# A message-passing kernel on one core: the node stage on 200 nodes in every second chunk, with other shares and shorter address loads

**Trace summary.** The page is one execution under the profiler, slowest core; times in us unless marked ns, Lnnn a source line. Parts: engine busy times, 40 slices in busy tenths (PEclk is TensorE's granted clock), DMA queues, the critical chain, the costliest instruction groups (busy, mean ns, idle before and its releaser), DMA issues.

```text
span 3443.9 us, 102491 instructions
## 1 busy us (share of the span) xinstructions
PE 2511.6 (73%) x14551; PEld 2419.1 (70%) x14551; DVE 2497.1 (73%) x26979; ACT 2865.0 (83%) x25084; POOL 2563.8 (74%) x2724
## 2 busy tenths in 40 slices
PE   4777777777777777777777777777777777777776
PEld 4777777776767767777767776767777777777776
DVE  6677777777777777777777777777777777777775
ACT  5788888888888888888888888888888888888885
POOL 6777777777777777777777777777777777777774
PEclk8555555555555555555555555555555555555555
DMA  7333333333333333333333333333333333333331
GB/s 191 64 67 70 77 68 67 67 76 71 67 67 68 76 70 67 67 67 74 74 67 68 67 73 74 67 67 67 77 70 67 68 67 76 72 67 67 69 78 31
DMA packets 193038, 247.57 MB, mean 72 GB/s; under 512 B 122402, under 2 KB 138644, under 8 KB 184228
## 3 DMA queue, kind: packets, MB, share of 16 engines
q1 hardware_dynamic: 104916, 150.76, 20.0%
q0 software_dynamic: 86912, 89.17, 12.4%
q10 hardware_dynamic: 528, 1.08, 0.1%
HBM read 230.44 MB, written 10.32 MB: 70 GB/s over the span
## 4 chain that ended last, share of the span: by engine, by line
DVE 35%; ACT 29%; issue 13%; PE 11%; DVEq 8%; ACTq 3%; DMA 1%; SPq 0%
ACT ps L649 23%; DVE ps L886 22%; DVEq L878 8%; PE ps L1121 5%; DVE Z L931 4%; DVE S L937 4%; PE ps L1107 3%; ACTq L644 3%; ACT E L656 3%; ACT ps L657 2%; DVE acc L905 1%; PE ps L1128 1%; DVE hot L920 1%; DVE cols L898 1%; DVE y L956 1%
## 5 line engine op out<-in xcount | busy, mean ns | idle before, releaser
L500 POOL DMA_INDIRECT G<-message_table,idx x2666 | 2515.3, 943 | 828.3 <-issue 785.1
L649 ACT COPY ps<-pairs 128x1 f32 x23224 | 2197.3, 152 | 463.4 <-issue 456.6
L886 DVE TENSOR_REDUCE ps<-pairs 128x1 f32 x23224 | 1498.7, 152 | 841.2 <-issue 839.4
L1121 PE MATMUL ps<-W_edge,ea 65*128 65x64 f32 x6250 | 1450.3, 419 | 0.9 <-DVE flag L998 0.5
L1107 PE MATMUL ps<-hot,S 128*65 128x32 f32 x6250 | 798.4, 295 | 868.0 <-DVE acc L905 827.5
L1107 PEld LDWEIGHTS ps<-hot,S 128*65 128x65 f32 x6250 | 734.3, 227 | 953.8 <-DVE S L937 936.8
L1121 PEld LDWEIGHTS ps<-W_edge,ea 65*128 65x128 f32 x6250 | 1402.4, 332 | 1.2 <-issue 0.6
L656 ACT ACTIVATE E<-Z,ln_alpha 128x320 f32<-128x320 f32 x625 | 348.8, 558 | 60.5 <-DVE Z L931 59.8
L931 DVE TENSOR_TENSOR Z<-G,ps 128x320 f32<-128x320 f32 x615 | 292.7, 476 | 19.9 <-PE ps L1128 17.5
L937 DVE SCALAR_TENSOR_TENSOR S<-E,ps 128x320 f32<-128x320 f32 x625 | 298.5, 478 | 9.1 <-ACT ps L657 9.1
L657 ACT ACTIVATE ps<-Z 128x320 f32<-128x320 f32 x625 | 261.2, 418 | 0.0
(11 more groups left out here) (109 smaller groups left out, 787.9 us busy)
## 6 DMA issues: line engine op xcount, KB each, us to landing
ea<-edge_t SPq DMA_DIRECT2D x125, 800.0 KB
G<-message_table SPq DMA_DIRECT2D x5904, 0.2 KB
G<-message_table,idx POOLq DMA_INDIRECT x2666
x_sb<-half_of SPq DMA_DIRECT2D x166, 84.0 KB
x_sb<-half_of SPq DMA_DIRECT2D x80, 116.0 KB
hx<-normed SPq DMA_DIRECT2D x125, 25.0 KB
hx<-x SPq DMA_DIRECT2D x125, 25.0 KB
out<-o_st SPq DMA_DIRECT2D x123, 25.0 KB
```

Of the source, the lines that this page charges most:

```text
L500: pool.indirect_dma_start(dst_rows, None, table, bass.IndirectOffsetOnAxis(idx[part][:, tile:tile + 1], 0)).then_inc(signal, 16)
L649: last = nc.scalar.copy(act_ps[:, k:k + 1], pairs[:, held_at(value, PAIRS_AT, NODES // 2)])
L886: last = nc.vector.tensor_reduce(out=dve_ps[par][:, k:k + 1], in_=pairs[:, held_at(value, PAIRS_AT, NODES // 2)], op=ALU.add, axis=AX.X)
L1121: last = mm(z_ps(slot)[:, t * D:(t + 1) * D], ea[par][0:D + 1, e0:e0 + TILE], W_edge[:, :], start=True, stop=not (offloaded and (q, t) in ...
```

**Old kernel.**

| what | value |
|---|---|
| median of 3 runs | 3445.43 us (3444.69 to 3448.49) |
| the profiled execution's own time | 3445.73 us |
| its span in the trace | 3443.9 us |
| PE busy | 2511.6 us (73%) |
| DVE busy | 2497.1 us (73%) |
| ACT busy | 2865.0 us (83%) |
| POOL busy | 2563.8 us (74%) |
| chain that ended last | DVE 35%, ACT 29%, issue 13%, PE 11%, DVEq 8%, ACTq 3% |
| DVE node instructions (seven groups, summed), 125 tiles | 186.6 us |
| granted TensorE clock | 0.51 of full speed |

**Task.**

```python
h = relu(layernorm(x))
row, col = src, dst                                   # dst is sorted
m = selu(concat([h[row], edge_attr]) @ W1a + b1a) @ W1b + b1b
summed = segment_sum(m, col, 12500)
counts = segment_sum(ones(400000), col, 12500)
mean = summed / maximum(counts, 1)[:, None]
g = concat([h, mean, u[0] for every node])
out = x + selu(g @ W2a + b2a) @ W2b + b2b
```

**Change tried.**

- The node stage runs in even chunks only. A tile has 200 nodes, two to a row (the first tile 100); there are 63 tiles in place of 125. The normalised rows are no longer stored to DRAM and read back: the matmul takes its columns from `pairs`, its sums from `acc` without a copy, and uses 128 x 128 block weights, with the bias in a matmul of its own. There is one transpose in place of two.
- On VectorE the counts and their reciprocal stand ahead of the columns of group 1, the output ahead of the columns of group 4, and each of them behind the first load of addresses of its group.
- Four tiles without a gather in 60 chunks (5, 7, ..., 123) in place of 40 (6, 9, ..., 123). SyncE fetches 56 rows per chunk in place of 48.
- VectorE copies 172 and 240 columns (of three and four tiles) in place of 168 and 232, ScalarE 156 and 216 in place of 168 and 232. Over the kernel this is 25,236 and 22,788 in place of 23,224 each.
- A turn's addresses are loaded in equal parts of up to 24 in place of parts of up to 32.

```diff
-NODE_Y = 128
+NODE_Y = 236
 LEFT_TILES = (((4, 4), (2, 4), (3, 4)), ((4, 4), (1, 4), (2, 4), (3, 4)))
-PLAN = [int(c >= 4 and c % 3 == 0) for c in range(CHUNKS)]
-ROWS = 48
+PLAN = [int(c % 2 == 1 and c > 4) for c in range(CHUNKS)]
+ROWS = 56
 COLS = [len(tiles) * TILE - ROWS for tiles in LEFT_TILES]
 COLS_MAX = max(COLS)
 LEFT = COLS_MAX + ROWS
-DVE_TURNS = ((40, 32, 32, 32, 32), (48, 44, 48, 44, 48))
-ACT_TURNS = ((40, 40, 36, 32, 20), (56, 52, 52, 44, 28))
+DVE_TURNS = ((40, 36, 32, 36, 32), (48, 48, 48, 48, 48))
+ACT_TURNS = ((36, 36, 32, 28, 20), (52, 48, 48, 40, 28))
+PART = 24
...
+PAIR_ROWS = 100
+FIRST_ROWS = 50
+NODE_TILES = 63
+TAIL = NODE_TILES - 1
 ROW_Q, ROW_T = LEFT_TILES[0][0]
-assert M * CHUNKS == NODES and M <= 128
+assert M * CHUNKS == NODES and 2 * (FIRST_ROWS + TAIL * PAIR_ROWS) == NODES and 2 * FIRST_ROWS == M
+
+
+def node_rows(k):
+    if k == 0:
+        return 0, FIRST_ROWS
+    return FIRST_ROWS + (k - 1) * PAIR_ROWS, PAIR_ROWS
...
         def runs(wanted):
 
...
+            n = len(wanted) // 4
+            parts = -(-len(wanted) // PART)
+            sizes = [4 * (n // parts + (j < n % parts)) for j in range(parts)]
+            return [(wanted[0] + sum(sizes[:j]), sizes[j]) for j in range(parts)]
...
+            def load_nodes(k):
+                r0, n = node_rows(k)
+                sp.dma_start(xn[0:n, k % 2, :], x_two[r0:r0 + n, :]).then_inc(xn_in[k % 2], 16)
+
+            def store_nodes(k):
+                r0, n = node_rows(k)
+                sp.dma_start(out_two[r0:r0 + n, :], o_st[0:n, k % 2, :]).then_inc(o_out[k % 2], 16)
...
-                if c >= 4:
-                    sp.wait_ge(nd.o, c - 2)
-                    store_nodes(c - 4)
-                load_nodes(c - 2, par, hx_in[par])
+                if par == 0:
+                    k = c // 2 - 1
+                    if k >= 1:
+                        sp.wait_ge(nd.o, k + 1)
+                        store_nodes(k - 1)
+                    load_nodes(k)
...
                     act.sem_inc(fill_step, 1)
-                    if c >= RAW:
-                        act.wait_ge(cols_ok, c - 1)
-                        act.sem_inc(fill_step, 1)
                 plan = PLAN[c + 1]
                 at = sum(ACT_TURNS[plan][:q])
                 for e0, n in runs(ACT_COLS[plan][at:at + ACT_TURNS[plan][q]]):
                     _, listed = nc.values_load_multi_w_load_instructions(
                         pair[par][0:1, e0:e0 + n], [mybir.EngineType.Activation], min_val=PAIRS_AT,
                         max_val=PAIRS_AT + 2 * NODES - 4, skip_runtime_bounds_check_because="made from src, which holds rows of x")
+                    if c >= RAW and q == 0 and e0 == ACT_COLS[plan][0]:
+                        act.wait_ge(cols_ok, c - 1)
...
             def chunk(c, par, fills=True):
-                m = c - 2
-                exp_relu(c, par, 0, fills=fills, later=True)
-                node_hT(m, nd)
-                if fills:
-                    fill(c, 1 - par, 0)
+                k = c // 2 - 1
+                rows = node_rows(k)[1]
+                exp_relu(c, par, 0, fills=fills)
                 exp_relu(c, par, 1, fills=fills)
                 exp_relu(c, par, 2, fills=fills, later=True)
-                node_exp(m, nd)
+                if par == 0:
+                    node_exp(k, nd, rows)
                 if fills:
                     fill(c, 1 - par, 2)
                 exp_relu(c, par, 3, fills=fills, later=True)
-                node_vT(m, nd)
+                if par == 0:
+                    node_vT(k, nd, rows)
                 if fills:
                     fill(c, 1 - par, 3)
-                exp_relu(c, par, 4, fills=fills, later=True)
-                if fills:
-                    fill(c, 1 - par, 4)
+                exp_relu(c, par, 4, fills=fills)
...
-            def fill(c, par, q):
+            def parts_of(c, q):
                 plan = PLAN[c + 1]
                 at = sum(DVE_TURNS[plan][:q])
...
+                return runs(DVE_COLS[plan][at:at + DVE_TURNS[plan][q]])
+
+            def addresses(par, e0, n):
+                _, listed = nc.values_load_multi_w_load_instructions(
+                    pair[par][0:1, e0:e0 + n], [mybir.EngineType.DVE], min_val=PAIRS_AT,
+                    max_val=PAIRS_AT + 2 * NODES - 4, skip_runtime_bounds_check_because="made from src, which holds rows of x")
+                return listed
+
+            def copy_columns(c, par, q, e0, listed, ends):
+                for e, value in zip(range(e0, e0 + len(listed)), listed):
+                    final = ends and e == e0 + len(listed) - 1
+                    if final and c * CG + q > 1 + RAW * CG - CG:
+
+                        dve.wait_ge(acc_ok, c * CG + (q - 1))
+                    last = nc.vector.tensor_reduce(out=dve_ps[par][:, e:e + 1], in_=pairs[:, held_at(value, PAIRS_AT, NODES // 2)],
+                                                   op=ALU.add, axis=AX.X)
...
-                if q == 0 and c >= RAW:
-                    choose_halves(c, par)
-                if fills:
-                    fill(c, 1 - par, q)
+
+            def message_out(c, par, q, first=False, fills=True):
+                slot = (par + q) % 2
...
+            def node_counts(k, w, own, rows):
+                dve.wait_ge(w.yz, k + 1)
+                nc.vector.tensor_scalar(rc[0:rows, 0, :], mean_of(rows)[:, :, D], 1.0, None, ALU.max).then_inc(own, 1)
+                dve.wait_ge(own, k * 3 + 1)
+                nc.vector.reciprocal(rc[0:rows, 1, :], rc[0:rows, 0, :]).then_inc(own, 1)
+
+            def node_mean(k, w, own, rows):
+                dve.wait_ge(own, k * 3 + 2)
+                nc.vector.tensor_tensor(y[0:rows, :].rearrange("r (b d) -> r b d", b=2), mean_of(rows)[:, :, 0:D],
+                                        rc[0:rows, 1, :].rearrange("r (b o) -> r b o", o=1).broadcast_to((rows, 2, D)), ALU.mult
+                                        ).then_inc(own, 1)
+
+            def node_first(k, w, own, rows):
+                dve.wait_ge(own, k * 3 + 3)
+                nc.vector.tensor_tensor(y[0:rows, :], y[0:rows, :], y_ps(rows), ALU.add).then_inc(w.y1, 1)
+
+            def node_s(k, w, rows):
+                dve.wait_ge(w.er, k + 1)
+                nc.vector.scalar_tensor_tensor(out=y[0:rows, :], in0=y_exp[0:rows, :], scalar=ALPHA, in1=y_relu_ps(rows),
                                                op0=ALU.min, op1=ALU.add).then_inc(w.v, 1)
 
...
+            def node_out(k, par, w, rows):
+                dve.wait_ge(w.o_ps, k + 1)
+                nc.vector.tensor_tensor(o_st[0:rows, par, :], o_ps(rows), xn[0:rows, par, :], ALU.add).then_inc(w.o, 1)
+
+            def free_output(k):
+                dve.wait_ge(o_out[k % 2], (k // 2 + 1) * 16)
+                dve.wait_ge(xn_in[k % 2], (k // 2 + 1) * 16)
+
+            def turn(c, par, q):
+
+                parts = parts_of(c, q)
+                for j, (e0, n) in enumerate(parts):
+                    listed = addresses(1 - par, e0, n)
+                    if j == 0:
+                        node_part(c, par, q)
+                    elif j == 1 and c >= RAW and par == 0 and q == 1:
+                        node_mean(c // 2 - 1, nd, loop_self, node_rows(c // 2 - 1)[1])
+                    copy_columns(c, 1 - par, q, e0, listed, ends=j == len(parts) - 1)
+                if c >= RAW and par == 0 and q == 1:
+                    node_first(c // 2 - 1, nd, loop_self, node_rows(c // 2 - 1)[1])
+
+            def node_part(c, par, q):
+
+                if c < RAW:
+                    return
+                if q == 0:
+                    choose_halves(c, par)
+                if par == 0:
+                    k = c // 2 - 1
+                    rows = node_rows(k)[1]
+                    if q == 1:
+                        node_counts(k, nd, loop_self, rows)
+                    elif q == 3:
+                        node_s(k, nd, rows)
+                    elif q == 4:
+                        free_output(k)
+                        node_out(k, k % 2, nd, rows)
+
+            def chunk(c, par, fills=True):
+                for q in range(CG):
+                    message_sum(c, par, q, fills=fills)
+                    if fills:
+                        turn(c, par, q)
+                    else:
+                        node_part(c, par, q)
+                        if par == 0 and q == 1:
+                            node_mean(c // 2 - 1, nd, loop_self, node_rows(c // 2 - 1)[1])
+                            node_first(c // 2 - 1, nd, loop_self, node_rows(c // 2 - 1)[1])
+                    message_out(c, par, q, fills=fills)
...
+            def node_linear(k, w, rows, held, sums, summed):
+
+                pe.wait_ge(w.o, k + 1)
+                mm(y_ps(rows), held, W_h[:, :], start=True, stop=False)
+                mm(y_ps(rows), ones[:, 0:rows], b_h[:, :], start=False, stop=True)
+                pe.wait_ge(*summed)
+                for b in range(2):
```

(175 more changed lines are left out.)

134 lines of the change are left out of this document (35 added, 99 removed).

**After the run.** Change in run time: +5.2%.

| | before | changed |
|---|---|---|
| median | 3446.66 us (3444.69 to 3448.49, 4 runs) | 3627.61 us (3623.41 to 3629.11, 4 runs) |
| ratio | 1 | 1.0523, 95% interval 1.0506 to 1.054 |
| span in the trace | 3443.9 us | 3625.1 us |
| DVE busy | 2497.1 us (73%) | 2562.1 us (71%) |
| ACT busy | 2865.0 us (83%) | 2785.1 us (77%) |

The kernel became 5.2% slower. A correction to the list of the change ahead of the prediction: the three-tile turns sum to 176 columns on VectorE and 152 on ScalarE (not 172 and 156), so VectorE copies 25,488 columns, 2,264 more than before, and ScalarE 22,536. In the changed kernel L895 is the column copy on VectorE (L886 before), L905 and L908 the column choice, L941 the sum into Z, L956 the counts, L962 the mean, L977 the node output.

What follows compares the result with a forecast made beforehand. VectorE's terms were to net some 100 us less, leaving GpSimd as the limit; 20 gathers fewer (25 us) and most of its 32.6 us of waits would bring the time to 3397 us, range 3374 to 3434.

Steps and rivals of the forecast that it cites:

- What bounds the kernel: Whole kernel: VectorE arrives last by about one per cent, GpSimd right behind; after the change GpSimd becomes the limit, 3397 us.
- The new waits for TensorE: On VectorE, counts and output ahead of the columns: perhaps 2 us in every second chunk, 120 us more.
- The gaps for the address loads: On VectorE ahead of the columns, 839 us in all: loads of 16 to 24 should take off 200 to 350 us.
- The columns: On VectorE: 2,012 more column copies at 64.5 ns, about 130 us more.
- The node work: On VectorE: 186.6 us of work done 63 times in place of 125 on wider rows, about 90 us less.
- ScalarE and SyncE: ScalarE copies 436 columns fewer, 41 us less; SyncE's 56 rows take 19.4 us, inside a chunk of 27.2 us.
- The prediction's own way to slower: On VectorE: second loads and new waits stay exposed while 130 us of columns are paid, near 3500 us; chance of slower 0.08.

**Why the prediction was wrong.**

The main cause of the loss is the new order on VectorE: in every second chunk the counts and the output of the node stage stand ahead of column copies that do not need them, and wait there for TensorE's node products. In the trace VectorE is idle for 178.8 + 135.1 = 313.9 us at these two places, against 5.9 us before. With only these instructions put back behind the columns, and all else as changed, the kernel took 3406.7 us in place of 3627.6 us, 1.1% less than the kernel before.

- **What bounds the kernel.** The prediction said that VectorE arrives last and GpSimd stands right behind it. This held for the kernel before: with nothing but smaller address loads there, VectorE waited 103.5 us for gathers and the time fell by only 15 us, to 3432.0 us. That GpSimd becomes the limit did not hold in the changed kernel, where it waited 254.6 us for VectorE. With the order put back these waits went to 26.2 us and the time came to 3406.7 us, near the 3397 us that the prediction had named for a kernel held by GpSimd.
- **The new waits for TensorE: the step that failed.** The prediction saw them and put the two together at 2 us in every second chunk, 120 us, with no row for the size. They took 2.9 us for the counts and about 2.1 us for the output in each of some 63 tiles, 314 us. The wait for the counts holds two things in a row on TensorE: the one-hot sum of the group before (1.27 us), which starts only as VectorE reaches its own message sum Z, and then all the node products, now with a bias matmul and two matmuls for the mean (1722.81 to 1725.07 us, 2.3 us).
- **The gaps for the address loads: mis-sized.** The prediction expected 200 to 350 us less. Measured were 170 us less, counting the gaps that the new order put in front of the column choice (94.1 us) and the mean (57.7 us). With the smaller loads alone in the kernel before, 146 us of gaps went, and the same column copies, in shorter runs, took 39 us longer, for which the prediction had nothing. The prediction had counted one gap for each turn (the columns of one group) and so treated the second load of a turn as nearly free; it costs a gap of about 0.45 to 0.56 us for 16 addresses and 0.95 us for 24.
- **The columns: mis-sized.** The prediction counted 2,012 more columns at 64.5 ns, 130 us. There are 2,264, and copying takes 170 us more: 146 us for them at that price, the rest from the shorter runs. With their address loads a column is nearer 95 ns: moving 1,476 columns from VectorE to ScalarE took 141 us off the time. With the new shares, rows and loads alone, the old node stage kept, the kernel took 3488.6 us, 1.3% more than before.
- **The node work: right.** The prediction expected 90 us less on VectorE, and its node groups fell from 186.6 to 92.5 us.
- **ScalarE and SyncE: near, and without effect.** ScalarE's copies fell by 47 us (41 were forecast), which is partly luck: 688 columns fewer were copied, not the 436 that the prediction counted. It waited 515 us for VectorE instead. SyncE's 56 rows took 20.8 us in the chunk shown, inside a chunk.

So a net of about 100 us less on VectorE was forecast, and VectorE's parts came to 214 us more; the span grew by 181 us. The prediction's own way to slower, new waits and second loads left exposed while the columns are paid, is what happened, but with larger waits than it had counted: it had put this near 3500 us.

That uneven chunks are the main cause is ruled out. With the four-tile chunks moved to the other parity, chunks took 28.8 and 27.5 us in place of 33.6 and 23.3 us, and the kernel still took 3606.2 us.

VectorE worked in strict order in every stretch shown: copies that needed nothing from TensorE stood 2.91 us behind the counts. A load of 16 addresses took 1.10 us and left 0.45 us idle, so VectorE's copies covered 0.65 us of it, about ten of them at 65 ns. The Trainium skill, page "TensorE: Matmul & The Clock Gate", section "Architectural detail: the array is 16× 32×32, not 1× 128×128", calls VectorE's queue a strict FIFO of 8 instructions; the trace agrees with the order. On the depth, an estimate from that page of the Trainium skill: 8 copies at 65 ns would cover 0.52 us of a load, somewhat less than the 0.65 us. No run here measures the depth by itself.

**What to carry to other kernels.**

An instruction that waits for another engine belongs behind independent work on an in-order engine, even where it is short: here it was 0.16 us of counting that cost 2.9 us of standing. When work is moved forward on the engine that sets the pace, add up what its producer must still do at that moment, the queued work ahead included. And price added work with the loads that feed it: a column was 65 ns by its busy time and about 95 ns in the time of the kernel.

**What the runs showed of the hardware.**

- Address loads took 1.10 us for 16 addresses, 1.60 us for 24 and 2.10 us for 32, some 62 ns for each further address (0.5 us / 8). A second load, behind 16 or 24 columns, left 0.45 to 0.56 us of idle time for 16 addresses and 0.95 us for 24: in these traces some 0.55 to 0.65 us of it ran under the copies ahead.
- A run of column copies cost some 0.10 us more for each time that it was split: 2.04 us for 32 in one run, 2 x 1.07 us in two. With as many columns, smaller loads alone took 39 us more of copying.
- Removing waits of 314 us gave 221 us: with them gone, gaps ahead of the columns grew by 74 us more than the gap ahead of the mean fell, most of it where loads now came behind the moved instructions.
- GpSimd's pace was the same in all seven kernels: 943 to 946 ns for a gather and a gap of 0.30 to 0.32 us, so that by this pace 20 gathers fewer are worth 25 us.
